# The first half of a two-direction LSTM scan by whole steps, and part of the row normalisation by GpSimd

**Profiler page.** The page is one execution under the profiler, slowest core; times in us unless marked ns, Lnnn a source line. Parts: engine busy times, 40 slices in busy tenths (PEclk is TensorE's granted clock), DMA queues, the critical chain, the costliest instruction groups (busy, mean ns, idle before and its releaser), DMA issues.

```text
span 1806.3 us, 78360 instructions
## 1 busy us (share of the span) xinstructions
PE 1549.5 (86%) x25216; PEld 1291.5 (72%) x25216; DVE 1444.7 (80%) x10012; ACT 1093.4 (61%) x8720; POOL 257.4 (14%) x337
## 2 busy tenths in 40 slices
PE   6999999999877777777767888888888888888887
PEld 5888888888666666666656777777777777777776
DVE  6999999999788888888876777777777777777776
ACT  5777777777666666666654455455554545545453
POOL 4222222222000000000001111111111111111111
PEclk7555555555555555555555555555555555555555
DMA  4111111111000000000000000000000000000000
GB/s 120 39 39 39 39 39 39 40 42 37 3 1 0 0 0 0 0 0 0 0 1 3 2 2 3 2 3 2 2 3 2 2 3 2 3 2 2 3 2 4
DMA packets 17737, 23.81 MB, mean 13 GB/s; under 512 B 12709, under 2 KB 12710, under 8 KB 17702
## 3 DMA queue, kind: packets, MB, share of 16 engines
q0 software_dynamic: 5120, 18.88, 3.7%
q1 hardware_dynamic: 12582, 4.50, 1.0%
HBM read 21.27 MB, written 2.10 MB: 13 GB/s over the span
## 4 chain that ended last, share of the span: by engine, by line
issue 30%; PE 29%; DVE 26%; POOL 8%; ACT 6%; DVEq 0%; DMA 0%; POOLq 0%; ACTq 0%
PE z_igo_f L570 11%; POOL ex L375 6%; PE z_f_f L570 5%; PE z_igo_b L570 5%; DVE gfcf L991 4%; ACT gff L391 4%; PE pB L570 4%; DVE pB L1000 3%; DVE pA L1000 3%; DVE hhif L1006 3%; PE pA L642 2%; POOL rstd L373 2%; DVE gfcb L991 2%; DVE csf L1000 1%; DVE csb L1000 1%
## 5 line engine op out<-in xcount | busy, mean ns | idle before, releaser
L570 PEld LDWEIGHTS z_igo_f<-hhif,hi 128*128 128x128 f16 x3072 | 222.4, 105 | 319.3 <-DVE hhif L1006 313.6
L570 PE MATMUL z_igo_f<-hhif,hi 128*128 128x16 f16 x3072 | 310.8, 182 | 140.4 <-DVE hhif L1006 129.6
L391 ACT ACTIVATE gff<-z_f_f 128x16 f32<-128x16 f32 x1024 | 187.5, 183 | 370.6 <-PE z_f_f L570 367.8
L570 PE MATMUL z_igo_f<-hhif,lo 128*128 128x16 f16 x3072 | 287.8, 174 | 0.0
L570 PE MATMUL z_igo_f<-hlof,hi 128*128 128x16 f16 x3072 | 233.0, 174 | 0.0
L570 PEld LDWEIGHTS z_igo_f<-hhif,lo 128*128 128x128 f16 x3072 | 230.8, 109 | 0.0
L991 DVE TENSOR_TENSOR gfcf<-gff,z_f_b 128x16 f32<-128x16 f32 x512 | 87.9, 172 | 153.7 <-ACT gff L391 147.2
L570 PE MATMUL z_f_f<-hlof,hi 128*128 128x16 f16 x1024 | 195.0, 190 | 0.0
L402 ACT ACTIVATE gof<-z_igo_f 128x16 f32<-128x16 f32 x1024 | 194.6, 190 | 0.0
L393 ACT ACTIVATE gif<-z_igo_f 128x16 f32<-128x16 f32 x1024 | 189.8, 185 | 0.0
L394 ACT ACTIVATE gfcf<-z_igo_f 128x16 f32<-128x16 f32 x1024 | 184.4, 180 | 0.0
(11 more groups left out here) (253 smaller groups left out, 6393.2 us busy)
## 6 DMA issues: line engine op xcount, KB each, us to landing
out_h<-yout SPq DMA_DIRECT2D x64, 32.0 KB
rows<-in_table,idx_c POOLq DMA_INDIRECT x58, 3.6
raw<-in_L_attn_Wd SPq DMA_DIRECT2D x2, 256.0 KB, 3.4
raw<-in_L_attn_Uf SPq DMA_DIRECT2D x1, 256.0 KB
raw<-in_L_attn_Ub SPq DMA_DIRECT2D x1, 256.0 KB
raw<-in_L_attn_Wf SPq DMA_DIRECT2D x2, 128.0 KB
raw<-in_L_attn_Wb SPq DMA_DIRECT2D x2, 128.0 KB
raw<-in_L_attn_Ud SPq DMA_DIRECT2D x1, 256.0 KB, 2.6
```

Of the source, the lines that this page charges most:

```text
L391: a.activation(gf[d][:], z_f[d][:, k * B:(k + 1) * B], ACT.Sigmoid, scale=1 / S).then_inc(af_, 1)
L570: return nc.tensor.matmul(o, l, r, start=start, stop=True, skip_group_check=True)
```

**Old kernel.**

| | before |
|---|---|
| median time | 1808.14 us |
| profiled execution, its own time | 1808.19 us |
| its span | 1806.3 us |
| busy: PE, DVE, ACT, POOL | 86%, 80%, 61%, 14% of the span |
| first gate of the scan starts at | 27.9 us |
| 300 to 400 us (first half of the scan): PE, DVE, ACT, POOL busy | 98.45, 93.59, 76.90, 23.76 us |
| 600 to 700 us (second half) | 77.99, 81.83, 67.00, 0.00 us |
| 900 to 1800 us (decoder) | 764.07, 664.78, 453.97, 140.49 us |

**Reference program.**

```python
idx = jnp.clip(x[..., None] + offsets, 0, INP_SIZE - 1)
gathered = emb[idx]
h = jnp.einsum('btkh,ohk->bto', gathered, W) + b
...
xn = (h - m) / jnp.sqrt(v + eps)
...
def step(carry, xw):
    h, c = carry
    z = xw + h @ U
    i, f, g, o = jnp.split(z, 4, axis=-1)
    i, f, g, o = sigmoid(i), sigmoid(f), tanh(g), sigmoid(o)
    c = f * c + i * g
    h = o * jnp.tanh(c)
    return ((h, c), h)
...
latent = concatenate([lstm(xn @ Wf + bf, Uf), lstm(xn @ Wb + bb, Ub, reverse=True)])
dec = lstm(latent @ Wd + bd, Ud, return_sequences=True)
```

**Change tried.** The first half of the scan gets the order of the second: both directions of a step side by side, one function `pair` for both halves on each engine. Each of four steps in turn (r = 0 to 3) takes a fixed share of a tile's embedding. The row tiles are padded to 640 columns, and the last slices are handled with 128 rows. VectorE's work for the embedding is laid behind the f direction's forget product, behind the b direction's, and behind the last state of the step. GpSimd takes over the addition of epsilon (`ve`), the normalised rows (`xn32`) and their low part (second half of `xn`) in the scan. The cell's waits are merged into one semaphore. In the decoder the forget gate is written to PSUM, and the cell's value is copied to SBUF each step (`keep`), from where the forget product reads it. The diff is cut; removed lines of the longer functions are left out.

```diff
-        rows = sb("rows", [P, LEAD, GK])
+        rows = sb("rows", [P, LEAD, NK * P])
...
-            return (x[:, 0:2 * B].rearrange("p (b k) -> p b k", k=2), x[:, 2 * B:3 * B], x[:, 3 * B:4 * B])
-
-        own = [(cs[d][:], tc[d][:], h32[d][:]) for d in range(2)]
-        late = [cell_bank(pA), cell_bank(pB)]
+            return (x[:, 0:2 * B].rearrange("p (b k) -> p b k", k=2), x[:, 2 * B:3 * B], x[:, 3 * B:4 * B], x[:, 4 * B:5 * B])
+
+        own = [(cs[d][:], tc[d][:], h32[d][:], gf[d][:]) for d in range(2)]
+        late = [cell_bank(x)[0:3] + (gf[d][:],) for d, x in enumerate((pA, pB))]
...
+            def normal_low(j):
+
+                pool.wait_ge(e_xnhi, SEED * (j + 4))
+                nc.gpsimd.tensor_tensor(xn[:, D:2 * D], xn32[:], xn[:, 0:D], ALU.subtract).then_inc(e_xn, SEED)
+
+            def normal(j, i, q, t):
+
+                normal_low(j)
+                pool.wait_ge(e_mv, SEED * (j + 5))
+                nc.gpsimd.tensor_scalar(ve[:], mv[:, 1:2], EPS, None, ALU.add).then_inc(e_ve, SEED)
+                embed(j, i, q, t, True)
+                pool.wait_ge(e_rstd, SEED * (j + 5))
+                nc.gpsimd.tensor_scalar(xn32[:], hx[:], mv[:, 0:1], rstd[:], ALU.subtract, ALU.mult).then_inc(e_xn32, SEED)
...
-                    embed(2 * i + q, i, q, True, True)
+                    normal(2 * i + q, i, q, True)
             for j in range(NCH - 8, NCH - 4):
-                embed(j, j // 2, j % 2, False, True)
+                normal(j, j // 2, j % 2, False)
+            normal_low(NCH - 4)
...
-            a.activation(gf[d][:], z_f[d][:, k * B:(k + 1) * B], ACT.Sigmoid, scale=1 / S).then_inc(af_, 1)
+            a.activation(home[d][3], z_f[d][:, k * B:(k + 1) * B], ACT.Sigmoid, scale=1 / S).then_inc(af_, 1)
...
+            def embed(r, i, q, t, n, x):
+
+                c = i + SEED * q
+                if r == 0 and t:
+                    act.wait_ge(e_conv, c + SEED * 5)
                     act.wait_ge(e_xnT, c + SEED * 4)
-                    nc.scalar.activation(xT[:, bass.ds(col, P)], pB[:, P:P + P // 2].bitcast(F16), ACT.Copy).then_inc(e_xT, SEED)
+                    nc.scalar.activation(rT_hi[:, q, 0:2 * P], pA[:, 0:2 * P], ACT.Copy, scale=SX).then_inc(e_hi, SEED // 2)
+                if r == 1 and t:
+                    act.wait_ge(e_c1, c + SEED)
+                    nc.scalar.activation(rT_hi[:, q, 4 * P:5 * P], pB[:, 0:P], ACT.Copy, scale=SX).then_inc(e_hi4, SEED)
+                if r == 1 and x:
+                    col = i * (P // STEPS) + 3 * P if q else (NCH - 1) * P - i * (P // STEPS)
+                    if t:
+                        act.wait_ge(e_lo0, c + SEED)
+                    else:
+                        act.wait_ge(e_xnT, c + SEED * 4)
+                    nc.scalar.activation(xT[:, bass.ds(col, P)], pA[:, 2 * P:2 * P + P // 2].bitcast(F16), ACT.Copy).then_inc(e_xT, SEED)
+                if r == 2 and t:
+                    act.wait_ge(e_tr, c + SEED * 7)
+                    nc.scalar.activation(rT_hi[:, q, 2 * P:4 * P], pA[:, 2 * P:4 * P], ACT.Copy, scale=SX).then_inc(e_hi, SEED // 2)
+                if r == 3 and n:
+                    col = (NCH - 3) * D - i * (D // STEPS) if q else i * (D // STEPS) + 2 * D
+                    act.wait_ge(e_xn32, c + SEED * 5)
+                    nc.scalar.activation(xn[:, 0:D], xn32[:], ACT.Copy).then_inc(e_xnhi, SEED)
+                    nc.scalar.activation(h1[:].rearrange("p c d -> p (c d)")[:, bass.ds(col, D)], hx[:], ACT.Copy).then_inc(e_h1, SEED)
...
+            def pair(i, home, t, norm, x, prep=False):
 
                 for s in range(STEPS):
                     n = i + s + 1
...
+                    q, r = divmod(s, SEED)
+                    act_step(0, s, home, zi[0], zf[0], af[0], dp[0], ao[0], n)
+                    act_step(1, s, home, zi[1], zf[1], af[1], dp[1], None, n)
+                    act_cell(0, home, at[0], dc[0], n)
                     act_out(1, s, ao[1])
...
+                    act_cell(1, home, at[1], dc[1], n)
+                    embed(r, i, q, t, norm[q], x[q])
+                    if prep:
+                        dec_hi(2 * s)
+                        dec_hi(2 * s + 1)
...
+            def product(q, part, dst):
+
+                for m, k in PRODUCTS[part]:
+                    last = mm(dst, (rT_hi, rT_hi, rT_lo)[k][:, q, m * P:(m + 1) * P], (cw_hi, cw_lo, cw_hi)[k][:, m, :],
+                              start=(m, k) == (0, 0))
+                return last
+
+            def embed(r, i, q, t, c, x):
+
                 j = i * 2 + q
...
+                if r == 0 and t:
+                    pe.wait_ge(s_rows[q], i * 16 + 32)
+                    pe.wait_ge(e_split, SEED * (j + 6))
+                    for m in range(2):
+                        nc.tensor.transpose(pA[:, m * P:(m + 1) * P], rows[:, q, m * P:(m + 1) * P], ident[:])
+                if r == 0 and x:
+                    if c and not t:
+                        pe.wait_ge(e_split, SEED * (j + 6))
+                    pe.wait_ge(e_xT, SEED * (j + 3))
                     pe.wait_ge(e_xn, SEED * (j + 4))
...
+                    nc.tensor.transpose(pA[:, 2 * P:2 * P + P // 2].bitcast(F16), xn[:], ident16[:]).then_inc(e_xnT, SEED)
+                if r == 1 and c:
+                    pe.wait_ge(e_hx, SEED * (j + 5))
+                    if t:
+                        nc.tensor.transpose(pB[:, 0:P], rows[:, q, (NK - 1) * P:], ident[:]).then_inc(e_t4, SEED)
+                    product(1 - q, slice(0, 5), pB[:, 2 * P:2 * P + D]).then_inc(e_c1, SEED)
+                if r == 2 and t:
+                    pe.wait_ge(e_lo, SEED * (j + 1))
+                    for m in range(2, 4):
                         tr = nc.tensor.transpose(pA[:, m * P:(m + 1) * P], rows[:, q, m * P:(m + 1) * P], ident[:])
...
+                    tr.then_inc(e_tr, SEED)
+                if r == 3 and c:
+                    if t:
+                        pe.wait_ge(e_r4, SEED * (j + 7))
+                    product(1 - q, slice(5, len(PRODUCTS)), pB[:, 2 * P:2 * P + D]).then_inc(e_conv, SEED)
...
             def pair(i, t, c, x):
 
                 for s in range(STEPS):
                     n = i * STEPS + s + 1
...
+                    half, r = divmod(s, SEED)
+                    cols = (i * P + (P + (half + 1) * SEED * B), (NCH - i) * P - half * SEED * B)
                     recur(0, UF, s, zi[0], zf[0], dhi[0], dlo[0], n)
                     recur(1, UB, s, zi[1], zf[1], dhi[1], dlo[1], n)
...
+                    if s == SEED and x[0]:
+                        pe.wait_ge(e_xT, SEED * (i * 2 + 4))
+                    if r == SEED - 1:
+                        pe.wait_ge(af[0], n)
+                    seed_input(0, r, 1 - half, cols[0])
+                    if r < SEED - 1:
+                        seed_input(1, r, 1 - half, cols[1])
+                    embed(r, i, half, t, c[half], x[half])
+                    if r == SEED - 1:
+                        pe.wait_ge(af[1], n)
+                        seed_input(1, r, 1 - half, cols[1])
...
+            def after_forget_f(r, i, q, t, n, x):
+
+                c = i + SEED * q
+                if r == 0 and n:
+                    dve.wait_ge(e_conv, c + SEED * 5)
+                    dve.wait_ge(e_h1, c + SEED * 4)
+                    v.scalar_tensor_tensor(out=hx[:], in0=pB[:, 2 * P:2 * P + D], scalar=1 / (SX * SW), in1=convb[:],
+                                           op0=ALU.mult, op1=ALU.add).then_inc(e_hx, SEED)
+                if r == 1 and n:
+                    dve.wait_ge(e_hx, c + SEED * 5)
                     v.bn_stats(st[:], hx[:]).then_inc(e_st, SEED)
...
+                if r == 2 and t:
+                    dve.wait_ge(e_hi4, c + SEED * 7)
+                    low_rows(q, slice(4 * P, 4 * P + D), pB[:, 0:D])
+                if r == 3 and t and q == 1:
+                    dve.wait_ge(e_hi, c + SEED * 7)
+                    low_rows(q, slice(3 * P, 3 * P + D), pA[:, 3 * P:3 * P + D])
+
+            def after_forget_b(r, i, q, t, n, x):
+
+                c = i + SEED * q
+                if r == 1 and n:
+                    dve.wait_ge(e_st, c + SEED * 5)
                     v.bn_aggr(mv[:], st[:]).then_inc(e_mv, SEED)
...
+                if r == 2 and t:
+                    low_rows(q, slice(4 * P + D, 5 * P), pB[:, D:P], e_r4)
+                if r == 3 and t and q == 1:
+                    low_rows(q, slice(3 * P + D, 4 * P), pA[:, 3 * P + D:4 * P], e_split)
+
+            def after_low_b(r, i, q, t, n, x):
+
+                c = i + SEED * q
+                if r == 0 and t:
+                    dve.wait_ge(e_hi, c + SEED * 6 + SEED // 2)
+                    low_rows(q, slice(0, P), pA[:, 0:P], e_lo0)
+                if r == 1 and t:
+                    dve.wait_ge(e_xT, c + SEED * 4)
+                    low_rows(q, slice(P, 2 * P), pA[:, P:2 * P], e_lo)
+                if r == 2 and t:
+                    dve.wait_ge(e_hi, c + SEED * 7)
```

(206 more changed lines are left out.)

98 lines of the change are left out of this document (5 added, 93 removed).

**Outcome.** The kernel now needs 1.6% more time.

The changed kernel takes 1836.89 us (1836.27 to 1837.28) against 1808.06 us of the kernel before in the same comparison: ratio 1.0158, 95% interval 1.0143 to 1.0173. It is slower by 28.8 us, where 22 us less had been forecast. Its profiled span is 1835.4 us, where before it was 1806.3 us.

A forecast was written before the change was run, and what follows sets the result against it. The prediction took step time, mostly in the scan's first half, as the bound, with TensorE waiting for VectorE's new state. Savings of 16, 4 and 2 us were summed to 22 us less: 1787 us, 8 times in 10 between 1764 and 1814.

The forecast's parts named there:

- Step time of whole steps with the embedding: First half of the scan: whole steps with the embedding were to take 1.78 us each, against 1.85 us staggered.
- 16 us less in the first half: First half of the scan: some 240 steps, each 0.065 us shorter, were to save 16 us.
- 0.5 to 0.55 us of embedding: TensorE, each whole step: the embedding's transposes and products were to just fit its idle time of some 0.6 us.
- 0.08 us a step for delayed forget products: VectorE: GpSimd's low split, waiting for ScalarE's high part, was often to delay the next forget product, costing 0.08 us a step.
- 0.03 us back from the merged wait: First half of the scan: merging the cell's waits was to return 0.03 us a step.
- The move to GpSimd: Scan: VectorE was to lose epsilon, normalised rows and low part to GpSimd, 14% busy before, keeping small pieces for its waits.
- The way to the other side: GpSimd's chain reaches TensorE too late: 0.7 us a tile, 42 us over 60 tiles, near 1828 us; slower had chance 0.21.
- The second half: Second half of the scan: the merged wait was to save perhaps 4 us.
- The decoder: Copy falls into an existing wait and the forget gate's write shortens: nothing to 6 us less, say 2.
- The tanh some 0.04 us dearer with the cell in SBUF: Cells in SBUF were to cost about 0.04 us more in the tanh (216 ns) than in PSUM.

**Why the prediction was wrong.**

The forecast was 1787 us (1764 to 1814; its terms of 16, 4 and 2 us less add up to 1786), that is some 22 us less than before. The kernel took 1836.89 us, 28.8 us more.

The main cause of the measured outcome: in each tile's fourth step ScalarE stops for GpSimd's normalised rows, which the changed program puts behind a gather that waits for the tile's last transposes and takes 1.10 us to issue. With the rows computed ahead of the gather, and nothing else changed in the program, the kernel took 1798.14 us in place of 1836.89 (0.9936 of the kernel before in the same comparison, in place of 1.0158). In the first half that is 467.1 us in place of 506.7: 39.6 us over the 56 tiles that still gather, 0.71 us a tile.

Point by point:

- *Step time of whole steps with the embedding, forecast 1.78 us: too low.* From the first to the last of the 60 copies of `h1` in the scan (29.0 to 465.8 us before, 36.6 to 506.5 after, 59 tiles of four steps), a step took 1.85 us before and 1.99 us after. With the rows ahead of the gather it took 1.83 us, with all three pieces on VectorE 1.87 us. So even without the stall the forecast of 16 us less in the first half was too large: with the rows ahead of the gather the first half got 6.4 us shorter (473.5 to 467.1), and with all three pieces on VectorE 4.4 us longer, while that whole kernel took 1808.56 us, the same as the kernel before. In the kernel with the early rows a tile's fourth step took 1.71 us on average, near the second half's 1.69, but its first step 1.96 and its second 1.87: it is there that the embedding does not fit. The forecast put 0.5 to 0.55 us of embedding into some 0.6 us in which TensorE stands idle in a second-half step, counted from the issue of the last matmul there; from the modelled end of that matmul the trace before shows 0.42 us, so the fit was tighter than it looked. Which engine holds those two steps was not tested, nor were the forecast's 0.08 us a step for delayed forget products and 0.03 us back from the merged wait measured apart.
- *The move to GpSimd, counted as work taken off VectorE by an engine that was 14% busy, with no wait for its results in the sum: this is the step that failed.* The share was read rightly (14% before, 18% after), but it says nothing of when a result comes. GpSimd runs its program in order; the rows were ready about 0.6 us too late (ScalarE's wait for them shows 56 times in the trace, 33.5 us), and ScalarE, also in order, holds the recurrence's next gate behind its copy. The same whole steps with the move (late rows) took 506.7 us in the first half, without it 477.9: the move cost 28.8 us where it was to save time.
- *The way to the other side was named: a chain through the gather's issue that comes too late, 0.7 us a tile, 42 us.* The chain was the right one, but the engine that waited was another: ScalarE met it first (33.5 us of waiting), and TensorE shows 0.0 us of idle time before its transposes of the normalised rows. That 0.71 us a tile came so near the forecast's 0.7 is therefore partly luck, as that was the price of a TensorE stall. The case was given as the exception, a chance of 0.21 for a slower kernel, when much of the timing could have been seen beforehand: in the new program the gather starts only behind the transposes of the third step, and its issue took 1.03 us in the trace of the kernel before, so rows computed behind it can hardly be ready when ScalarE comes to its copy in the fourth step.
- *The move was the harm in both orders.* In the staggered order the same move, with the rows behind the gather, took 1850.25 us against 1809.92. There VectorE's forget product of b was not lengthened under the gather's issue (0.17 to 0.18 us, against 0.40 in the changed kernel), so the loss does not come from GpSimd slowing that instruction.
- *The second half, forecast 4 us less from the merged wait:* 1.2 us less (438.5 to 437.3). *The decoder, forecast 2 us less:* 3.9 us less (849.7 to 845.8). The gate's write to PSUM took 168 ns in place of 184, as forecast in kind, and the forget product that reads it 175 in place of 172; what the copy costs was not told apart. *The tanh some 0.04 us dearer with the cell in SBUF:* 216 ns in the first half after as well, 168 in the second, where the cell lies in PSUM.

The sum closes: whole steps with the pieces on VectorE +4.4 us in the first half, the move with late rows +28.8 us more (477.9 to 506.7), the lead +0.9, the second half -1.2 and the decoder -3.9 make +29.0 us, and the spans differ by 29.1.

**What to carry to other kernels.**

Before work goes to an engine that looks idle, write down that engine's program order and ask what each result stands behind: an engine 14% busy can still deliver late, if an instruction ahead of the result waits for something else. Put what others wait for ahead of what only feeds a later tile: the gather could not start before the transposes anyway, and the time of that wait held the rows for nothing. When two changes come together, run each alone: here whole steps alone were worth nothing, and the move to GpSimd on top of them cost 28.8 us of the first half with the rows behind the gather, and gained 10.4 us of the kernel with the rows ahead of it.

**What the runs showed of the hardware.**

The normalised rows took 649 ns on GpSimd where VectorE took 315 (2.1 times as long), epsilon 233 ns against 127 (1.8 times), the low part 307 ns against 199 (1.5 times); spans on GpSimd are rough. The Trainium skill's page "GPSIMD Engine Reference" says in its introduction that VectorE is roughly 2 times as fast at ordinary elementwise arithmetic. The trace agrees for the rows and for epsilon, and shows less for the low part.

VectorE's instructions were in places longer while GpSimd worked: in the changed kernel the new state of direction b took 0.28 us under GpSimd's rows (a mean of 175 ns in the kernel before, of 169 with the pieces on VectorE), and the forget product of b took 0.40 us under the gather's issue, where the median over the scan's first half is 151 ns. Both read two tiles of SBUF, and both were so in every tile from 100 to 400 us (0.21 to 0.28 us, and 0.39 to 0.40). The Trainium skill's page "GPSIMD Engine Reference" lists in its section "Specifications" that the SBUF interfaces are shared with VectorE, with contention for VectorE's instructions with two SBUF inputs. The new state of b agrees, but the low part of f, which reads two SBUF tiles as well, took only 0.19 to 0.22 us under the same rows. The forget product is not settled: with the three pieces on VectorE, it took 0.15 us at 305.70, inside a gather issue that ran from 305.13 to 306.16, and with the rows ahead of the gather 0.18 us, so that overlap alone does not lengthen it to 0.40. These lengthenings are not needed for the loss, as the staggered order shows, where the move cost 37.2 us in the first half with this product at 0.17 to 0.18 us. That they add little to it in the changed kernel is argued, not shown: they fall before or during ScalarE's wait for the rows, which would be longer without them.
